# A product that nobody reads, ahead of TensorE's output products and of every second mixing

**Profile.** How to read it: one execution, slowest core, us unless ns; L and a number is a source line. 1 busy time by engine, 2 the same in 40 slices (tenths; PEclk the granted TensorE clock), 3 DMA queues, 4 the chain that set the end, 5 groups by cost and what they waited for, 6 DMA issues and landing times. The chain is left out here.

```text
span 4736.5 us, 90236 instructions
## 1 busy us (share of the span) xinstructions
PE 3889.7 (82%) x22026; PEld 2768.8 (58%) x22026; DVE 3808.6 (80%) x22176; ACT 2206.3 (47%) x7588; POOL 2568.9 (54%) x4937
## 2 busy tenths in 40 slices
PE   5888888888888888888888888888888579888688
PEld 3555555555555555555555655555555457656477
DVE  4899999999999999999999999999999432456522
ACT  2555555555555555555555555555555233323142
POOL 2666666666666666666666666666666321011210
PEclk8777777787787788777777777778887679877699
DMA  2111111111111111111111111111111100000000
GB/s 77 25 28 27 25 27 26 26 26 25 25 25 27 27 28 25 25 27 27 26 25 25 25 25 25 26 26 28 27 27 26 44 1 1 1 1 1 1 1 19
DMA packets 176316, 110.29 MB, mean 23 GB/s; under 512 B 74418, under 2 KB 172852, under 8 KB 175796
## 3 DMA queue, kind: packets, MB, share of 16 engines
q1 hardware_dynamic: 175796, 104.51, 12.7%
HBM read 16.39 MB, written 2.10 MB: 4 GB/s over the span
## 5 line engine op out<-in xcount | busy, mean ns | idle before, releaser
L736 DVE MATCH_REPLACE8 left<-top,left 128x112 f32<-128x112 f32 (+17 forms) x5408 | 1410.9, 267 | 0.0
L750 DVE MAX8 top<-left 128x8 f32<-128x112 f32 (+18 forms) x5600 | 1370.2, 284 | 3.4
L666 ACT COPY pT<-bank 128x128 f32<-128x128 f32 (+11 forms) x1536 | 346.3, 265 | 920.8 <-PE bank L594 912.4
L587 PE MATMUL bank<-gathered,pre 128*128 128x40 f32 (+31 forms) x2048 | 572.2, 401 | 177.3 <-DMA gathered<-dots 161.1
L594 PE MATMUL bank<-spost,e 128*128 128x128 f32 (+15 forms) x2816 | 589.6, 346 | 119.6 <-POOL spost L856 119.6
L594 PEld LDWEIGHTS bank<-spost,e 128*128 128x128 f32 (+15 forms) x2816 | 398.5, 198 | 319.6 <-POOL spost L856 145.2
L587 PEld LDWEIGHTS bank<-gathered,pre 128*128 128x128 f32 x2048 | 395.1, 233 | 301.3 <-DMA gathered<-dots 213.5
L854 POOL TENSOR_TENSOR rtotal<-total,minus_one 128x2 f32<-128x2 f32 x512 | 375.5, 733 | 359.2 <-ACT e L651 182.1
L839 POOL TENSOR_SCALAR below<-mixed,top 128x136 f32<-128x136 f32 (+8 forms) x576 | 568.4, 998 | 0.2 <-DVE top L750 0.2
L856 POOL TENSOR_SCALAR spost<-post,rtotal 128x128 f32<-128x128 f32 x1024 | 402.7, 404 | 109.5 <-PE bank L594 63.2
L832 POOL TENSOR_TENSOR mixed<-mixed,causal 128x8 f32<-128x8 f32 x640 | 134.6, 219 | 560.6 <-ACT mixed L643 554.2
(11 more groups left out here) (208 smaller groups left out, 7272.7 us busy)
## 6 DMA issues: line engine op xcount, KB each, us to landing
gathered<-dots SPq DMA_DIRECT2D x32, 144.0 KB
gathered<-dots SPq DMA_DIRECT2D x32, 140.0 KB
gathered<-dots SPq DMA_DIRECT2D x32, 136.0 KB
gathered<-dots SPq DMA_DIRECT2D x32, 132.0 KB
v<-in_mem_v SPq DMA_DIRECT2D x32, 128.0 KB, 4.0
gathered<-dots SPq DMA_DIRECT2D x32, 128.0 KB
ew<-in_ew SPq DMA_DIRECT2D x16, 256.0 KB, 5.6
gathered<-dots SPq DMA_DIRECT2D x32, 124.0 KB
```

What stands on the lines that cost most here:

```text
L587: nc.tensor.matmul(mix_bank[k % 2][:, 0:w], pre[:, now[n // TILES], :], gathered[:, k % DR, 0:w], start=True, stop=True).then_inc(s_mix, 1)
L666: last = act.copy(pT[half][k][rows, :, at:at + ROWS], post_bank[n % 2][rows, k * P:(k + 1) * P].rearrange("p (h i) -> p h i", i=ROWS))
L736: at[n] = link(dve.match_replace(to, top[:, n % TOPS, r - 8:r], remaining(n, r - 8), TAKEN))
L750: found = dve.max(top[:, n % TOPS, r:r + 8], remaining(n, r))
```

**Starting point.**

| what | before |
| --- | --- |
| time, median of 3 (lowest to highest) | 4722.99 us (4717.73 to 4729.4) |
| the profiled execution: its time, its span | 4738.23 us, 4736.5 us |
| busy TensorE matmul / VectorE / ScalarE / GpSimd | 3889.7 / 3808.6 / 2206.3 / 2568.9 us |
| matmul instructions | 22026 |
| mean granted TensorE clock | 0.791 |
| output products (L594), busy | 589.6 us, 2816 instructions recorded |
| mixings (L587), busy | 572.2 us, 2048 instructions |

**Computes.**

```python
dots = jnp.einsum('bhid,bhjd->bhij', q, k) * SCALE
dots = jnp.einsum('bhij,hk->bkij', dots, pre)       # "mixing"
neg = -jnp.finfo(dots.dtype).max
...
dots = jnp.where(causal[None, None], neg, dots)
vk = jax.lax.top_k(dots, TOPK)[0][..., -1:]
dots = jnp.where(dots < vk, neg, dots)
attn = jax.nn.softmax(dots, axis=-1)
attn = jnp.einsum('bhij,hk->bkij', attn, post)      # "output product"
out = jnp.einsum('bhij,bhjd->bhid', attn, v)
```

**Modification.** Ahead of each output product, TensorE multiplies the identity with 128 columns of a weight tensor into columns 384 to 511 of the bank that the product is about to use. Ahead of each mixing with an even place in the order it does so with 224 columns into columns 288 to 511 of the first mixing bank. Nothing reads these columns. The new product stands behind the wait for the bank and ahead of the wait for the operand, and for that the two waits have changed places in both functions.

```diff
+            def pe_warm(bank, first):
+
+                nc.tensor.matmul(bank[:, first:512], ident[:, :], wq[:, 0, 0:512 - first], start=True, stop=True)
+
             def pe_mix(pe, n):
                 k, w = mixed_at[n], width(n % TILES)
+                wait(pe, s_x, k - 1)
+                if k % 2 == 0:
+                    pe_warm(mix_bank[0], J)
                 pe.wait_ge(s_gath[k % DR], 16 * (k // DR + 1))
-                wait(pe, s_x, k - 1)
                 nc.tensor.matmul(mix_bank[k % 2][:, 0:w], pre[:, now[n // TILES], :], gathered[:, k % DR, 0:w],
                                  start=True, stop=True).then_inc(s_mix, 1)
 
             def pe_post(pe, n):
+                wait(pe, s_p, n - 1)
+                pe_warm(post_bank[n % 2], 3 * P)
                 pe.wait_ge(s_spost, n + 1)
-                wait(pe, s_p, n - 1)
                 for k, (j, m) in enumerate(key_chunks(width(n % TILES))):
```

**Predicted.** The prediction took VectorE as attention's tightest engine, with its wait for ScalarE ending each step. Price 1.4 less clock gain 2.0 gave -0.6 us a step, about -18 us in all: 4705 us, range 4630 to 4790 us.

**Effect.** Run time went up by 2.2%.

| what | before | after |
| --- | --- | --- |
| time, median (lowest to highest) | 4726.07 us (4717.73 to 4729.4) | 4829.36 us (4822.35 to 4845.19) |
| span of the profiled execution | 4736.5 us | 4843.5 us |
| matmul instructions, TensorE busy | 22026, 3889.7 us | 25098, 4103.8 us |
| mean granted clock | 0.791 | 0.877 |

The ratio is 1.022, with a 95% interval of 1.0199 to 1.0241: the kernel became slower by 2.2%. Two slow executions further down, one of 9781.92 us of the kernel before and one of 4907.34 us of the last experiment, are in no ratio.

The account below looks back on a forecast made before the run.

Parts of the forecast that it names:

- The step that failed: Attention: extra TensorE work elsewhere in a step is free; only the last 20 us of each of 32 steps count.
- The clock: Last 20 us of a step: mean granted clock rises from about 0.75 to 0.85 or more, wait falls some 2 us.
- The price of a product: Last 20 us: about 0.3 us per 128 columns, 0.45 us per 224; six on the path, 2.1 us at full clock.
- The 0.7 us of price: Last 20 us of a step: part of the 2.1 us price that ScalarE's own backlog of copies hides.
- The late part: Last 20 us of each step: price 1.4 less clock gain 2.0, -0.6 us a step, about -18 us in all.
- The other side: Attention: clock stays, added products cost some 2.8 us a step, nothing comes back: 4810 us; slower by over 0.3% had 0.34.

Follow-up runs that it names:

- the last experiment: Changed kernel cut to four added products a step, ahead of output products of tiles 6, 14, 16 and 28, against the kernel before: 4733.13 us against 4732.56 us, ratio 1.0001.

**Why the prediction was wrong.**

**The cause.** The change is slower because most of the unread products ahead of output products stand in TensorE's queue with no wait ahead of them, and TensorE's queue is closed into a ring with ScalarE and GpSimd: an output product is followed by ScalarE's copy of it, that by the exponential of a later pair of tiles, that by GpSimd's row sums and scaled matrix, and that by the later pair's output product. What such a product adds, the ring carries on, and the step becomes longer. With the products ahead of output products alone (32 a step) the kernel took 4859.22 us against 4719.6 us. With those ahead of mixings alone (16 a step) it took 4701.33 us, so these are a gain. With 12 of the output products' a step, all in the first 28 us or so, it took 4802.47 us against 4732.56 us: TensorE reached the output projection 1.71 us later, and the step was 1.80 us longer. With four a step, each at a place where TensorE waits for GpSimd, nothing was lost (4733.13 against 4732.56 us); that kernel has the two waits in the changed order as well, so the order isn't the cause. The ring was traced through in the early tiles only; for the rest of a step it is concluded from the step's length and from the run with nothing added in the last eight tiles.

**The step that failed: "So extra TensorE work elsewhere in a step should be free, and the end moves by what happens in the last 20 us of each of 32 steps."** It rested on VectorE being the tightest engine, busy 2424 of 2600 us. The run with added products everywhere but in a step's last eight tiles refutes it: 4870.1 us against 4719.6 us, 4.7 us a step. VectorE's 7.3 us wait for ScalarE, once a step, had been read as time lost at one spot. It is VectorE's slack against the other three. A delay of TensorE that no wait takes up shows there, or as a new wait: after the change VectorE's waits at the masked multiplication, at the minimum over the low tiles, at the feed-forward sum and at the first comparison grew by 104 us in all, and the span by 107 us. In the Trainium skill, Perfetto Trace Analysis, Identifying the Most-Contended Engine, the engine of the highest occupancy is the one to optimize first. By that rule VectorE would be the one here, and in this trace it does have the highest share in attention, 93%, but the experiments show that the measured changes went by TensorE's order.

**The clock: it rose more than forecast, but its worth was sized too high, and the delay outweighed it.** The prediction took a rise in a step's last 20 us from 0.75 to 0.85 or more, and 2 us less wait for it, from two steps of the kernel before (5.89 us of wait at a clock of 0.83, 8.85 us at 0.67, its longest). Read over the same 20 us of 31 steps, the mean clock went from 0.76 to 0.92, and the mean wait from 7.3 us not down but up to 8.3 us. Within the kernel after, nine steps with a clock of 0.83 in that stretch have a mean wait of 8.89 us, and eleven with 1.00 one of 7.84 us: about 1 us less for 0.17 more clock. At the same 0.83, nine steps of the kernel before have 5.94 us, so some 3 us came on top. A fast clock shortens what TensorE does there; it doesn't make up for arriving late. Where no product stood ahead of output products, the clock and the shorter waits for gathers did bring their gain: with the products ahead of mixings alone, the wait fell to 184.9 us from 224.8 us in all, 1.3 us a step in the profiled executions; by the medians that kernel gained 0.6 us a step.

**The price of a product was somewhat low, the number of them far too low.** The forecast had 0.3 us at full clock for 128 columns. Three in the early tiles, with nothing to hide them, cost 1.34 us at full clock, 0.45 us each; 12 a step made the step 1.8 us longer, 0.15 us each, net of what clock and waits gave back. But six a step were counted, and 24 more ahead of output products stand before tile 24. The 0.7 us of price that a backlog of ScalarE's copies was to hide has no row behind it, and no run measured it.

**The late part was right in direction, its size in part by luck.** The forecast for the last 20 us alone was -0.6 us a step, -18 us in all. With products only while TensorE is at the last eight tiles the kernel took 4689.92 us against 4719.6 us, -0.9 us a step. There the products stand near the waits for gathers. In the run with the mixings' products alone these waits fell from 110.5 to 53.1 us between 1000 and 3600 us, and the clock rose to 0.87; how the gain divides between the two wasn't measured. And of the 38.3 us by which the profiled span with late products alone was shorter, 23.3 us were VectorE's own instructions taking less time (3785.3 us against 3808.6 us busy), for which the forecast had no term.

**The other side was named with the wrong mechanism.** The prediction put 4810 us on a clock that stays where it is. The time came out near that, at 4829 us, with the clock in attention up from 0.79 to 0.90.

In the Trainium skill, TensorE: Matmul & The Clock Gate, in The mechanism under packing small matmuls, matmuls are described as strictly in order, "no reordering". The traces agree: in the run with 12 products a step the output product of tile 4 began at 1610.55 us, 0.33 us behind the start of the unread product ahead of it.

What stays open: how much of the loss after tile 10 comes from output products and how much from the six mixings' products that also stand before tile 24. Only the products of tiles 30 to 9, those of four tiles with a wait, and those of the late eight tiles were run by themselves. Open, too, is why VectorE's busy time differs from run to run: it is 19.2 us above the kernel before with the 12 products at a step's start, 27.3 us with none in the last eight tiles, and 2.3 us after the whole change.

**What to carry to other kernels.**

Filler work for TensorE's clock is free only behind an operand that really is late. Ahead of each place, read the timeline for an idle time longer than the filler. Where two products follow one wait, as the pairs here, the filler ahead of the second has no wait of its own to stand in. And the engine with the highest busy share needn't be the one that sets the pace: if it has one long wait per round, see who ends that wait, and follow those engines round the whole loop before calling their work free.

**What was not expected of the hardware.**

More TensorE activity at one place didn't keep the clock up at another. Windows of one step of the run with 12 products a step at its start, from the masked multiplication to the output projection, and from there to the next masked multiplication (length, then busy us and instructions of TensorE's matmuls, its weight loads, VectorE, ScalarE and GpSimd, then the granted clock, the DMA share and GB/s):

```profile
1594.11:1615.60 21.49, 17.21 (x157) 11.75 (x157) 21.05 (x156) 9.00 (x39) 13.55 (x29) 0.98 0.04 10
1615.60:1709.87 94.27, 82.92 (x379) 58.69 (x379) 83.92 (x507) 50.74 (x178) 59.28 (x116) 0.73 0.17 29
```

and of the kernel before:

```profile
2023.65:2044.20 20.55, 15.48 (x136) 9.97 (x137) 20.11 (x148) 8.76 (x39) 13.49 (x29) 0.89 0.06 13
2044.20:2136.21 92.01, 79.84 (x376) 56.42 (x376) 85.74 (x516) 50.56 (x178) 59.89 (x116) 0.77 0.18 29
```

The clock is 0.98 where the products stand, against 0.89, and 0.73 behind them, against 0.77. These are single steps, and they differ from step to step. The means over the steps between 1000 and 3600 us are 0.97 against 0.88 in the first 21.5 us of a step, and 0.76 against 0.77 behind that: the clock is higher where the products stand and all but unchanged where they don't. Over the whole of that stretch this run has 0.80 and the kernel before 0.79. The place counts as well as the amount: the 16 products a step ahead of mixings, 3584 columns, brought 0.87, and the 32 ahead of output products, 4096 columns, only 0.84.
